# A graph layer with a routed feed-forward network on one core: where the residual's sum is formed

## The edit

GpSimd has a new operation in each step, `sum_in`: it adds `x_in` to the rectified part in place. VectorE's two residual operations become one, with the row sum taken in it. VectorE's weights of tile c+4 come ahead of the residual of c+3 instead of behind the split of the transposed rows. ScalarE rectifies tile c+4 ahead of the normalized rows of c+3 instead of behind them. GpSimd's fourth list write of a group comes ahead of the count of the next group instead of behind it.

```diff
@@ GpSimd
+            def sum_in(j, c):
+                u = c % 2
+                pool.wait_ge(S["relu_ready"], j * 4 + (c + 1))
+                pool.wait_ge(x_loaded[u], (j * 2 + (c // 2 + 1)) * 16)
+                pool.tensor_tensor(out=acc_t[:, u, 0:D], in0=acc_t[:, u, 0:D], in1=x_in[:, u, :], op=ALU.add
+                                   ).then_inc(S["sum_in_ready"], 1)
...
                     power_of(j, c + 3)
+                if is_tile(j, c + 4, TL):
+                    sum_in(j, c + 4)
+                if is_group(j, c, 8):
+                    write_list(j + (c - 8) // GROUP, 3)
                 if is_group(j, c, 4):
                     count(j + (c - 4) // GROUP)
                     order_weights(j + (c - 4) // GROUP)
-                for i in range(GROUP):
+                for i in range(GROUP - 1):
@@ ScalarE
+                if is_tile(j, c + 4, TL):
+                    relu_of(j, c + 4)
                 if is_tile(j, c + 3, TL):
                     normalize(j, c + 3)
-                if is_tile(j, c + 4, TL):
-                    relu_of(j, c + 4)
@@ VectorE
             def weight(j, c):
                 u = c % 2
+                wait(dve, S["relu_ready"], j * 4 + c)
                 dve.wait_ge(acc_loaded[u], (j * 2 + (c // 2 + 1)) * 16)
@@
-                dve.wait_ge(x_loaded[u], (j * 2 + (c // 2 + 1)) * 16)
+                dve.wait_ge(S["sum_in_ready"], t + 1)
                 wait(dve, S["z_ready"], t - 3)
                 order.done(dve.scalar_tensor_tensor(out=x1[:, v, :], in0=exp_y[:, :], scalar=1.0,
-                                                    in1=x_in[:, u, :], op0=ALU.min, op1=ALU.add))
-                order.wait()
-                dve.wait_ge(S["relu_ready"], t + 1)
-                dve.sem_inc(S["relu_seen"], 1)
-                order.done(dve.tensor_tensor_reduce(
-                    out=x1[:, v, :], in0=x1[:, v, :], in1=acc_t[:, u, 0:D], scale=1.0, scalar=0.0,
-                    op0=ALU.add, op1=ALU.add, accum_out=x_sum[:, :]))
+                                                    in1=acc_t[:, u, 0:D], op0=ALU.min, op1=ALU.add,
+                                                    accum_out=x_sum[:, :]))
@@
                     glu(j, c)
+                if is_tile(j, c + 4, TL):
+                    weight(j, c + 4)
                 if is_tile(j, c + 3, TL):
                     residual(j, c + 3)
                 if is_tile(j, c, TL):
                     gT(j, c)
                 if is_tile(j, c + 2, TL):
                     xnT(j, c + 2)
-                if is_tile(j, c + 4, TL):
-                    weight(j, c + 4)
```

More of the change, by code:

```diff
@@ L46 @@
 EDGE_STEPS = 10
-ROUTE_STEPS = 31
+ROUTE_STEPS = 27
 GROUP = 4
@@ L272, in build @@
             acc_added where_begun where_read where_written first_ready idx_used up_loaded up_split uphi_ready
-            var_ready rstd_ready logit_ready e_ready scale_ready gathers_begun copies_begun whi_ready relu_seen up_seen squares_seen exp_seen placed_seen
+            var_ready rstd_ready logit_ready e_ready scale_ready gathers_begun copies_begun whi_ready sum_in_ready up_seen squares_seen exp_seen placed_seen
             list_begun raw_zero bias_loaded bias_hi bias_ready table_hi table_ready table_saved routed_saved
```

## The program it belongs to

```python
def _L0_gnn_ref(x, W, a, src, dst):
    h = x @ W
    al, ar = h @ a_l, h @ a_r
    e = exp(-leaky_relu(al[src] + ar[dst], 0.1))
    rowsum  = segment_sum(e, src, N)
    h_prime = segment_sum(e[:, None] * h[dst], src, N)
    return elu(h_prime / (rowsum[:, None] + 1e-5))

def _L0_ffn_ref(x, ...):              # 8 routed experts (top 2), 2 shared ones, hidden size 64
    scores = softmax(x @ gate_w + gate_b)
    weights, indices = top_k(scores, 2)
    routed = sum(weights * swiglu of the two chosen experts)
    return mean over the shared experts + routed

x = x + _L0_gnn_ref(layernorm(x), W, a, src, dst)       # x: 10000 x 1024 float32, 10000 edges
x = x + _L0_ffn_ref(layernorm(x)[None], ...)
```

## Where the time went without the edit

| | |
|---|---|
| median of 3 runs | 2480.76 us (2479.84 to 2481.58) |
| profiled execution | 2477.53 us, span 2475.8 us |
| busy over the span | PE 90%, DVE 73%, ACT 53%, POOL 55% |
| 1350 to 1750 us, in the routing stage: steps | about 50, four of them 31.3 us (1505.02 to 1536.34) |
| in 1450 to 1550 us: busy | PE 86.56, DVE 86.46, ACT 76.54, POOL 48.67 us |
| VectorE's three operations of a tile's weights | 0.54 us (1509.12 to 1509.66) |
| ScalarE from the residual's end to the end of tanh | 1.52 us; exponential 1.15, rectifying 1.13, normalized rows 1.25 us |
| GpSimd's count and order of a group | 3.4 us (1493.84 to 1497.19) |
| gather of `acc`: issue to landing | lowest 4.3, median 5.1, highest 7.9 us |

### Profiler output for the unedited kernel

One profiled execution on the slowest core, in us unless ns is written; L12 is line 12 of the kernel. 1 busy time (PEld: TensorE's weight loads), 2 busy tenths in 40 slices (PEclk: granted clock), 3 DMA queues, 4 the chain that ended last, 5 costly groups with the idle time before them and its releaser, 6 DMA issues.

```text
span 2475.8 us, 46282 instructions
## 1 busy us (share of the span) xinstructions
PE 2233.9 (90%) x12337; PEld 1900.0 (77%) x12338; DVE 1798.5 (73%) x4969; ACT 1302.5 (53%) x1907; POOL 1366.3 (55%) x1508
## 2 busy tenths in 40 slices
PE   3999999999999999974788888888859999999997
PEld 2888888888888888863677777777748888888885
DVE  8666666666666666625788888888758788888875
ACT  3222222322322322325677777777537777777784
POOL 5455455555455555522345544444457877777784
PEclk9999999999999999996999999999979999999998
DMA  5344454455555555545878788778534577777540
GB/s 198 118 140 136 128 147 148 132 146 153 138 150 158 142 150 161 147 120 163 278 240 244 240 239 235 244 232 241 175 116 98 134 178 168 159 172 168 120 85 5
DMA packets 182997, 405.28 MB, mean 164 GB/s; under 512 B 74411, under 2 KB 89455, under 8 KB 182635
## 3 DMA queue, kind: packets, MB, share of 16 engines
q0 software_dynamic: 83248, 206.89, 34.7%
q1 hardware_dynamic: 99706, 197.94, 24.8%
HBM read 249.76 MB, written 227.80 MB: 193 GB/s over the span
## 4 chain that ended last, share of the span: by engine, by line
PE 59%; DVE 15%; issue 11%; DMA 9%; POOL 3%; ACT 1%; DVEq 1%; POOLq 1%; SPq 0%; ACTq 0%
PE hp L1524 35%; PE agg L1542 6%; PE pu L1681 5%; DMA rows_t<-normed,tok_T 4%; DMA listed<-tok,place_idx 3%; DVE x L1215 3%; PE tp L1670 3%; PE pu L1682 3%; DVE xnT_lo L1239 2%; DVE z_t L1252 2%; DVE glu_e L1485 2%; PE dp L1706 1%; PE tg L1706 1%; PE tg L1707 1%; PE dp L1707 1%
## 5 line engine op out<-in xcount | busy, mean ns | idle before, releaser
L1524 PE MATMUL hp<-w_hi,aggT_hi 128*128 128x512 f32 x1264 | 404.2, 401 | 0.0
L1524 PE MATMUL hp<-w_hi,aggT_lo 128*128 128x512 f32 x1264 | 397.3, 395 | 0.0
L1524 PE MATMUL hp<-w_lo,aggT_hi 128*128 128x512 f32 x1264 | 397.2, 395 | 0.0
L1524 PEld LDWEIGHTS hp<-w_lo,aggT_hi 128*128 128x128 f32 x1264 | 237.5, 188 | 57.6
L1524 PEld LDWEIGHTS hp<-w_hi,aggT_lo 128*128 128x128 f32 x1264 | 237.5, 188 | 57.2
L1524 PEld LDWEIGHTS hp<-w_hi,aggT_hi 128*128 128x128 f32 x1264 | 231.9, 188 | 50.2
L844 ACT ACTIVATE x_e<-dst_rows,affine 128x1024 f32<-128x1024 f32 x79 | 98.4, 1245 | 260.6 <-DVE affine L1140 260.6
L795 POOL DMA_INDIRECT out<-sum_t,tok_T x105 | 167.2, 1593 | 112.4 <-DVE sum_t L1441 82.5
L625 POOL DMA_INDIRECT acc_t<-acc,where_t x79 | 81.9, 1037 | 262.2 <-DVE minus_mean L1224 226.5
L558 POOL DMA_INDIRECT where<-edge_no,first_idx x79 | 81.3, 1029 | 229.5 <-DVE first_idx L1134 220.0
L531 POOL DMA_INDIRECT src_rows<-in_x,edge_idx x79 | 96.7, 1224 | 200.9 <-DMA src_keys<-in_keys 188.0
(11 more groups left out here) (238 smaller groups left out, 6280.5 us busy)
## 6 DMA issues: line engine op xcount, KB each, us to landing
acc<-result SPq DMA_DIRECT2D x79, 520.0 KB, 4.9
x_in<-in_x SPq DMA_DIRECT2D x79, 512.0 KB, 4.7
normed<-xn SPq DMA_DIRECT2D x78, 512.0 KB, 3.4
out<-z_t SPq DMA_DIRECT2D x78, 512.0 KB
up_raw<-in_up SPq DMA_DIRECT2D x38, 136.0 KB, 4.7
src_keys<-in_keys SPq DMA_DIRECT2D x79, 64.0 KB, 3.0
w_raw<-in_w SPq DMA_DIRECT2D x8, 512.0 KB, 9.6
second_d<-first SPq DMA_DIRECT2D x1, 4096.0 KB, 13.2
```

The source lines that it names most:

```text
L1524: mm = pe.matmul(out_ap[:, c0:c1], left, right[:, c0:c1], start=s, stop=e)
```

## Timing with the edit

Run time went up by 3.1%.

The changed kernel took 2559.41 us (median of 4 runs, 2553.53 to 2563.65) against 2481.17 us before (2479.84 to 2485.47): a ratio of 1.0311, with a 95% interval from 1.0286 to 1.0335. It is 78 us slower. The span of its profiled execution is 2557.3 us. All of the loss lies in the routing stage: from the end of the first tile's residual mean to the end of the last tile's it took 715.6 us, against 636.5 before.

The account below looks back on a forecast made before the run. The prediction took VectorE's order to bound the routing stage before, and a new gather loop after: four steps 4 x 8.0 + 1.2 = 33.2 us instead of 31.3, about 30 us over 17 groups; forecast 2510 us, between 2476 and 2540.

Parts of the forecast that it names:

- the gather's landing: Routing stage: the gather of tile c+5 was taken to land 5.1 us after its issue.
- the hold behind a group's count: GpSimd, once in four steps: list write, count and order, 3.4 us behind the addition, hold the next gather up 1.2 us.
- VectorE bound the stage before, and 1.45 us of a step leave it: Routing stage: one residual operation, 1.23 us plus 0.22 us of wait, leaves VectorE's step of 7.8 us.
- The loop of gather, weights and residual: Routing stage, new loop: 0.92 us to the gather, 5.1 landing, 0.54 weights, 1.41 residual with mean; about 8.0 us a step.
- Four steps take 31.3 us before and 33.2 us after, and 17 groups lose 30 us: Routing stage: 4 x 8.0 + 1.2 = 33.2 us instead of 31.3; some 17 groups in the steady part give 30 us.
- The loop through GpSimd's addition: Routing stage: residual, tanh, exponential, rectifying, GpSimd's addition, residual; about 7.5 us with 2.35 us of addition, 8.3 with 3.2.
- If the gather lands in 4.3 us: Routing stage, faster case: 7.5 us loop decides, four steps 30.0 us, kernel near 2457 us; chance of faster 0.22.

## Review

### Why the prediction fell short

That the kernel gets slower, and by which mechanism, was right; the size was not: 2510 us with an upper bound of 2540 were forecast, and 2559 us were measured. Two terms of the sum were too small: the gather's landing, 5.1 us where 5.6 were measured, and the hold behind a group's count, 1.2 us where 2.2 were measured. The main cause of the measured outcome is the new place of VectorE's weights, with GpSimd's addition next in line. The weights wait for the gather of the next tile's rows, and this gather starts only when the residual ahead of them has ended. Once the weights stand ahead of the next residual, gather and residual take turns: VectorE stood there in 44 steps of 44, for 108.6 us in 400. With the weights alone put back, 36 of the 78 us came back. With the weights alone moved in the kernel before, the kernel lost 92.5 us, in one run. The other 41 us hang on GpSimd's addition: with the weights back and the addition half as long, the time was that of the kernel before (ratio 1.000). Halving the addition with the weights left ahead gave 15 us. The same cut was worth 42 us with the weights back, so the two causes do not simply add up.

Point by point:

- **VectorE bound the stage before, and 1.45 us of a step leave it.** Right: the fused operation takes 1.23 us, and VectorE's busy time fell by 87 us. None of it shortened the kernel, since VectorE idled for the gather instead, 108.6 us in 400.
- **The loop of gather, weights and residual takes about 8.0 us a step, with 5.1 us for the landing.** The mechanism is right; the term that was mis-sized is the landing. It was 5.6 us in the mean in the changed kernel, so the loop took about 8.5 us. Over four steps that is 2.1 us. The gather did not become slower: the 5.1 us are the median of the kernel before, whose 50 landings run from 4.3 to 7.9 us with a mean of 5.54 us. Four different steps add up by their mean, and the median left out the slow one of the four (7.2 us in the mean). That the landing would stay the same in another kernel was not sure either: over the tiles of even number alone its mean was 6.0 us before, 5.5 us in the changed kernel, 5.0 us with the weights alone moved and 6.3 us with them put back. Which transfer holds it up was not tried.
- **The group's count and list write hold the next gather up by 1.2 us.** This is the other mis-sized term: it was 2.2 us, as the gather started 3.2 us after the residual instead of 0.97. The 1.2 us were an estimate without a sum behind it. In the step measured the first operation of the count, which began beside the residual, took 1.19 us instead of 0.46; the count and order ended 2.1 us after the residual, and GpSimd needed another 1.14 us from there to the gather's record.
- **Four steps take 31.3 us before and 33.2 us after, and 17 groups lose 30 us.** The 31.3 us are one group; the mean of 64 steps is 7.96 us, 31.9 for four. The difference of 1.9 us would be 32 us in 17 groups. With the measured terms the sum is 4 x 8.5 + 2.2 = 36.2 us against 31.9, and 17 groups give 73 us; measured were 36.4 us and 78 us in all.
- **The loop through GpSimd's addition is about 7.5 us.** The addition was forecast well: 2.35 us, and 2.38 measured. The product of 2.35 us that it was read from does not stand for one slowed by VectorE, though: it began 1.3 us ahead of VectorE's operation, and the three products behind it took 3.0 to 3.3 us. In the changed kernel the loop was hidden by the gather. With the weights put back it was 8.06 us a plain step, since the exponential then waits 0.3 us for the weights and the handoffs add up, and the step behind each count took 2.4 us more.
- **If the gather lands in 4.3 us, the kernel gets faster, near 2457 us, with 30.0 us for four steps.** Not tried with the weights ahead. With the weights put back, and so the gather out of the loop altogether, the four steps took 35.0 us and the kernel was still 41 us slower than before, so that 30.0 us look too low.

### What to carry to other kernels

An operation that is moved ahead in an engine's program takes its waits along: before moving it, follow what it waits for back to what starts that, and see whether the operations that it now stands ahead of are among them. A sum over steps wants the mean of a term: a median of 5.1 us between 4.3 and 7.9 hides the slow step that comes once in four. A duration that nothing waited for in the trace before may also differ once it closes a loop. And work that is handed to an idle engine costs its time when it lands between two steps of the same loop, and more when that engine also starts the transfers.

### What the runs showed of the hardware

While VectorE works on an operation with two inputs in SBUF, a GpSimd operation that starts after it waits for its end, and so does GpSimd's issue of an indirect transfer. With the weights put back, the list write starts 0.10 us after the fused residual (GpSimd, then VectorE):

```profile
1512.76 2.11 POOL L698 DMA_INDIRECT listed<-tok,place_idx  x1 [0.19 <-issue]
...
1512.66 1.23 DVE L1228 SCALAR_TENSOR_TENSOR x<-exp_y,acc_t 128x1024 f32<-128x1024 f32 x1 [1.90 <-POOL acc_t L680]
```

It took 2.11 us there and ended 0.98 us after the residual. In the changed kernel a list write that started 0.9 us ahead of the residual took 1.11 us. Which of the two starts first decides: in the kernel before, 13 list writes that started with VectorE's second residual operation, less than 0.01 us after its recorded start, took 1.10 to 1.12 us, and that operation 1.26 instead of 1.23 us. The sum of two classes took 1.19 us in one step of the changed kernel, where it began within the residual, and 0.45 to 0.46 us in the kernel before, where none did. The Trainium skill says in "SBUF — State Buffer", section "SBUF: two separate sides", that a VectorE operation with two SBUF inputs and a GpSimd operation that reads SBUF exclude one another for the whole instruction, whichever starts first. The stalled sum agrees with it: it started 0.34 us into the residual and ended 0.30 us after it.

The other surprise is that the gather's landing depends on the order of the program at the same size. From 1230 to 1740 us, over the tiles of even number, its mean was 5.0 us with the weights alone moved, 5.5 us in the changed kernel, 6.0 us in the kernel before, 6.3 us with the weights put back and 6.4 us with the addition cut to half as well. It is not the load alone: from 1350 to 1750 us the kernel with the weights put back kept the DMA engines busy for 0.72 of the time and the kernel before for 0.80, and the gather took longer in the first (6.3 against 6.0 us). Why is open.
